# First cross attention: dense 128-row score products with masked copies of K in place of 32-row products

### What does this kernel compute?

```python
def _L0_xattn_ref(kv, q, Wq, bq, Wk, bk, Wv, bv, Wo, bo):   # kv = ctx_1024, q = layernorm(x)
    hd = 8; scale = hd ** (-0.5)
    qh, kh, vh = heads(q @ Wq.T + bq), heads(kv @ Wk.T + bk), heads(kv @ Wv.T + bv)   # (8, 16, 256, 8)
    scores = jnp.einsum('bhqd,bhkd->bhqk', qh, kh) * scale
    mask = jnp.arange(Lkv)[None, :] <= jnp.arange(Lq)[:, None]
    scores = jnp.where(mask[None, None], scores, -jnp.inf)
    attn = jax.nn.softmax(scores, axis=-1)
    out = jnp.einsum('bhqk,bhkd->bhqd', attn, vh)
    return out.transpose(0, 2, 1, 3).reshape(Bb, Lq, Dm) @ Wo.T + bo
```

### Which lines change?

A function of its own, `cross_causal`, takes the place of `cross` for the first cross attention; the second keeps `cross`. Products now use all 128 rows. Q is used as it is stacked, four heads (a quad) to 128 rows. For K there are two rings of three slots of 128 x 1024, zero but for four blocks: rows 32i to 32i+32 hold head i of the quad in columns 256i to 256i+256. These blocks are copied from the K stack by DMA within SBUF, four transfers a quad for each ring; the rest of the slots is cleared once. A look-ahead unit makes 512 columns in one product: four heads' first 128 keys for the first 128 queries (u = 0), or two heads' 256 keys for the other queries (u = 1, 2). VectorE reduces 512 columns, three times a quad. A head's scores by key are one product of 384 columns for the maxima and two of 256 and 128 with the masked K as weight, all on 128 rows. The look-ahead is 6 quads instead of 23 heads, and the selector table is made by a copy instead of transposes. Values, exponentials and tails keep their form.

The core of the diff:

```diff
+        def cross_causal(cx, stats):
...
+            AHEAD = 6
+            QK = 4 * S
+            NCOL = 3 * P
...
+            SEL = own("SEL", H * P, F32R)
+            MT = own("MT", 2 * NCOL, F32R)
+            RING = own("RING", 6 * QK, F32R)
+            KA = [RING[:, u * QK:(u + 1) * QK] for u in range(3)]
+            KB = [RING[:, u * QK:(u + 1) * QK] for u in range(3, 6)]
...
+                    pool.wait_ge(n_("rows_of"), 1)
+                    pool.tensor_copy(SEL[:, :].rearrange("p (h c) -> p h c", h=H),
+                                     over(rows_of.rearrange("p g i -> p (g i)"), P, 2)).then_inc(n_("table"), 1)
+                    for u in range(2):
+                        pool.tensor_copy(KA[u], over(MX[:, 0:1], QK, 2)[:, 0, :]).then_inc(n_("table"), 1)
...
+                    def ahead(n, u):
+
+                        c = quad(n)[2]
+                        wait(pe, "max", 3 * n + u - 2)
+                        if u == 0:
+                            pe.wait_ge(n_(f"ka{n % 3}"), 64 * (n // 3 + 1))
+                            keys = KA[n % 3].rearrange("p (i k) -> p i k", i=4)[:, :, 0:P]
+                            pe.matmul(PS[:, 0, :], QS[:, c:c + P], keys, start=True, stop=True, skip_group_check=True)
+                            last = pe.matmul(PS[:, 0, :], MASK, over(identb[:, :], 4), start=False, stop=True,
+                                             skip_group_check=True)
+                        else:
+                            pe.matmul(PS[:, u, :], QS[:, c + P:c + S], KA[n % 3][:, (u - 1) * 2 * S:u * 2 * S],
+                                      start=True, stop=True, skip_group_check=True)
+                            last = pe.matmul(PS[:, u, :].rearrange("p (x c) -> p x c", x=2)[:, :, P:S], MASK,
+                                             over(identb[:, :], 2), start=False, stop=True, skip_group_check=True)
+                        last.then_inc(n_("A"), 1)
+
+                    def head(h):
+
+                        n, i = divmod(h, 4)
+                        b, g, c = quad(n)
+                        wait(pe, "exp", slot(h) - 2)
+                        if h % H == 0:
+                            pe.wait_ge(n_("exp"), max_slot(b) + 1)
+                        if i == 0:
+                            pe.wait_ge(n_(f"kb{n % 3}"), 64 * (n // 3 + 1))
+                        to = PS[:, 3 + slot(h) % 3, :]
+                        keys = KB[n % 3][:, i * S:(i + 1) * S]
+                        m = (b % 2) * NCOL
+                        pe.matmul(to[:, 0:NCOL], SEL[:, (h % H) * P:(h % H + 1) * P], MT[:, m:m + NCOL],
+                                  start=True, stop=True, skip_group_check=True)
+                        pe.matmul(to[:, 0:S], keys[:, 0:P], QS[:, c:c + S], start=False, stop=True,
+                                  skip_group_check=True)
+                        last = pe.matmul(to[:, S:NCOL], keys[:, P:S], QS[:, c + P:c + S], start=False, stop=True,
+                                         skip_group_check=True)
+                        last = pe.matmul(to[:, 0:NCOL].rearrange("p (x c) -> p x c", c=P)[:, 0:3:2, :], identb[:, :],
+                                         over(MASK, 2), start=False, stop=True, skip_group_check=True)
+                        last.then_inc(n_("S"), 1)
...
+                    keep_busy(12)
+                    for n in range(AHEAD):
+                        for u in range(3):
+                            ahead(n, u)
+                            keep_busy(1)
+                    maxima(0)
+                    for h in range(NH):
+                        b, m = divmod(h, H)
+                        if m == 13 and b + 1 < B:
+                            maxima(b + 1)
+                        head(h)
+                        n = h // 4 + AHEAD
+                        if n < NQ and h % 4 != 1:
+                            ahead(n, (0, None, 1, 2)[h % 4])
+                        if h >= 5 and h % 4 == 1:
+                            for t in range(2):
+                                values((h - 5) // 4, t)
...
+                    def maximum(n, u):
+                        b, g, _ = quad(n)
+                        if g == 0 and u == 0:
+                            wait(dve, "mp", b - 1)
+                        dve.wait_ge(n_("A"), 3 * n + u + 1)
+                        if u == 0:
+                            dve.tensor_reduce(M[b % 2][:, 0, 4 * g:4 * g + 4],
+                                              PS[:, 0, :].rearrange("p (i k) -> p i k", i=4), AX_X, ALU.max)\
+                                .then_inc(n_("max"), 1)
+                        else:
+                            dve.tensor_reduce(M[b % 2][:, 1, 4 * g + 2 * u - 2:4 * g + 2 * u],
+                                              PS[:, u, :].rearrange("p (i k) -> p i k", i=2), AX_X, ALU.max)\
+                                .then_inc(n_("max"), 1)
...
+                    for t_ in KA[2:] + KB:
+                        dve.tensor_copy(t_, over(zero, QK, 2)[:, 0, :]).then_inc(n_("cleared"), 1)
+                    for n in range(AHEAD):
+                        for u in range(3):
+                            maximum(n, u)
...
+                    def banded(ring, name, n):
+
+                        c = quad(n)[2]
+                        for i in range(4):
+                            r = slice(32 * i, 32 * i + 32)
+                            sp.dma_start(ring[n % 3][r, i * S:(i + 1) * S].bitcast(F32), KS[r, c:c + S].bitcast(F32))\
+                                .then_inc(n_(f"{name}{n % 3}"), 16)
+
+                    def keys_ahead(n):
+                        if n == 2:
+                            sp.wait_ge(n_("cleared"), 1)
+                        wait(sp, "A", 3 * (n - 2))
+                        banded(KA, "ka", n)
+
+                    def keys_of(n):
+                        if n == 0:
+                            sp.wait_ge(n_("cleared"), 4)
+                        wait(sp, "S", 4 * (n - 2))
+                        banded(KB, "kb", n)
+
+                    for n in range(3):
+                        keys_ahead(n)
+                    for n in range(3):
+                        keys_of(n)
+                    for n in range(3, AHEAD + 3):
+                        keys_ahead(n)
+                    for n in range(NQ):
+                        if n + AHEAD + 3 < NQ:
+                            keys_ahead(n + AHEAD + 3)
+                        if n + 3 < NQ:
+                            keys_of(n + 3)
...
-        phase(cross, 0, "f0_stats")
+        phase(cross_causal, "f0_stats")
```

More of the change, by code:

```diff
@@ L611, in build, with own, stack_col, spread @@
         NH = B * H
+        def cross_causal(cx, stats):
+            L = 0
+            z = f"y{L}_"
+            n_ = lambda s: sem(z + s)
+            NQ = NH // 4
+            AHEAD = 6
+            QK = 4 * S
+            NCOL = 3 * P
+            def own(name, n, dt=F32):
+                return cx.enter_context(nc.sbuf_tensor(f"{name}{L}", [P, n], dt))
+            QS = own("QS", B * 4 * S, F32R)
+            KS = own("KS", B * 4 * S, F32R)
+            SEL = own("SEL", H * P, F32R)
[3 more added lines that the diff above has]
+            KB = [RING[:, u * QK:(u + 1) * QK] for u in range(3, 6)]
+            parts = [RING[:, 2 * QK + u * 4 * G:2 * QK + (u + 1) * 4 * G].rearrange("p (k a t) -> p k a t", k=2, a=2)
+                     for u in range(2)]
+            cut, at = arena(cx, 6400)
+            MASK = cut(P, BF16)
+            MX = cut(2 * P)
+            MX4 = MX.rearrange("p (t i r) -> p t i r", t=2, i=4)
+            M = [cut(2 * H).rearrange("p (t h) -> p t h", t=2) for _ in range(2)]
+            zero = cut(1)
+            start_of_rest = at[0]
+            rows_of = cut(H).rearrange("p (g i) -> p g i", i=4)
+            hn = [cut(G) for _ in range(NG)]
+            hT = [cut(G) for _ in range(2)]
+            cg = [cut(G) for _ in range(2)]
+            bq = cut(1)
+            wq = cut(D)
+            def stack_col(b, g):
+                return (g * B + b) * S
+            def spread(g, x4, jj):
+                v = VBALL[:, 2 * g:2 * g + 2].rearrange("p b t (x j c) e -> p (b t) x j c e", x=2, j=2)
+                return v[:, :, x4, jj, :, 16 * jj:16 * jj + DH]
+            with nc.Block() as block:
+                @block.gpsimd
+                def _(pool):
+                    values_cleared(pool, range(2), n_("ones"))
+                    pool.wait_ge(n_("hn"), 2)
+                    pool.memset(MX, 0.0).then_inc(n_("zeroed"), 1)
+                    pool.memset(MASK, 0.0).then_inc(n_("zeroed"), 1)
+                    pool.wait_ge(n_("zeroed"), 2)
+                    pool.affine_select(out=MASK, in_=MASK, compare_op=ALU.is_ge, fill=-BIG, base=0,
+                                       pattern=[[1, P]], channel_multiplier=-1).then_inc(n_("table"), 1)
+                    pool.wait_ge(n_("rows_of"), 1)
[3 more added lines that the diff above has]
```

(315 more changed lines are left out.)

### Where does the old version spend its time?

One profiled execution on the slowest core, in us unless ns is written; L12 is line 12 of the kernel. 1 busy time (PEld: TensorE's weight loads), 2 busy tenths in 40 slices (PEclk: granted clock), 3 DMA queues, 4 the chain that ended last, 5 costly groups with the idle time before them and its releaser, 6 DMA issues. The chain is left out here.

```text
span 991.8 us, 19587 instructions
## 1 busy us (share of the span) xinstructions
PE 910.9 (92%) x7818; PEld 524.4 (53%) x7818; DVE 528.3 (53%) x1422; ACT 404.3 (41%) x734; POOL 124.5 (13%) x300
## 2 busy tenths in 40 slices
PE   3789989999998988998986999999989999999996
PEld 2547655555554555554664555555545444444442
DVE  4563645555533497798366466665335034434354
ACT  2343523444444764211534045555536533333310
POOL 4305110000000311461210110010000000000000
PEclk9999999999999999999998999999999999999999
DMA  5000100000000000000010000000013496766777
GB/s 189 1 1 1 43 1 2 1 2 2 1 2 2 1 1 1 0 1 1 1 43 0 1 3 4 4 3 4 3 40 138 95 198 150 166 144 154 158 171 181
DMA packets 12682, 47.35 MB, mean 48 GB/s; under 512 B 1840, under 2 KB 3888, under 8 KB 8496
## 3 DMA queue, kind: packets, MB, share of 16 engines
q1 hardware_dynamic: 12592, 46.10, 19.1%
HBM read 44.52 MB, written 1.57 MB: 46 GB/s over the span
## 5 line engine op out<-in xcount | busy, mean ns | idle before, releaser
L1108 DVE TENSOR_REDUCE AR<-PS 128x3 f32<-128x384 f32 (+1 forms) x256 | 160.0, 625 | 138.7 <-PE PS L974 73.1
L1195 ACT ACTIVATE AR<-PS 128x384 f32<-128x384 f32 (+1 forms) x256 | 139.2, 545 | 146.4 <-PE PS L974 79.8
L1929 PE MATMUL PS<-AR 128*128 128x512 f32 x256 | 126.6, 594 | 4.4 <-DVE AR L1838 4.4
L958 PE MATMUL PS<-KS,QS 32*128 32x256 f32 (+1 forms) x512 | 126.5, 326 | 0.0
L1899 PE MATMUL PS<-AR 128*128 128x512 f32 x256 | 126.2, 592 | 0.0
L938 PE MATMUL PS<-QS,KS 32*128 32x256 f32 (+1 forms) x512 | 119.9, 313 | 4.6 <-ACT AR L1195 3.1
L949 PE MATMUL PS<-MT,SEL 32*128 32x256 f32 (+1 forms) x512 | 120.0, 313 | 0.0
L938 PEld LDWEIGHTS PS<-QS,KS 32*128 32x128 f32 x512 | 74.9, 183 | 69.1 <-issue 38.0
L1838 DVE TENSOR_TENSOR AR<-AR,VA 128x512 f32<-128x512 f32 x64 | 43.9, 692 | 79.8 <-PE PS L1929 48.0
L1929 PEld LDWEIGHTS PS<-AR 128*128 128x128 f32 x256 | 48.2, 190 | 67.3 <-issue 58.1
L958 PEld LDWEIGHTS PS<-KS,QS 32*128 32x128 f32 x512 | 74.9, 183 | 12.7 <-issue 12.7
(11 more groups left out here) (289 smaller groups left out, 1534.1 us busy)
## 6 DMA issues: line engine op xcount, KB each, us to landing
AR<-gates SPq DMA_DIRECT2D x64, 512.0 KB, 6.6
AR<-in_ctxT SPq DMA_DIRECT2D x8, 256.0 KB, 3.2
AR<-in_wup SPq DMA_DIRECT2D x8, 256.0 KB, 4.7
AR<-in_wdown SPq DMA_DIRECT2D x8, 256.0 KB, 6.1
W<-in_wts SPq DMA_DIRECT2D x2, 768.0 KB, 9.5
X<-in_x SPq DMA_DIRECT2D x4, 256.0 KB, 3.6
out_x<-AR SPq DMA_DIRECT2D x4, 256.0 KB, 2.0
RO<-in_rows SPq DMA_DIRECT2D x1, 738.0 KB, 6.8
```

What stands on the lines that cost most here:

```text
L958: pe.matmul(PS[:, a % 3, c0:c0 + KEYS[t]], QS[r:r + 32, bass.ds(stack_col(b, g) + t * P, P)], KS[r:r + 32, bass.ds(stack_col(b, g), KEYS[t])],
L1108: dve.tensor_reduce(M[b % 2][:, :, pos_], PS[:, a % 3, 0:NCOL].rearrange("p (x c) -> p x c", x=NBLK), AX_X, ALU.max).then_inc(n_("max"), 1)
L1195: act.activation(PT[:, h % 8, 0:NCOL], PS[:, 3 + slot(h) % 3, 0:NCOL], ACT.Exp)\
L1929: pe.matmul(acc(c), WD[:, k * P:(k + 1) * P], hw[n % 3], start=False, stop=True, skip_group_check=True).then_inc(m_("down"), 1)
```

### How fast was the old version?

| what | value |
| --- | --- |
| times of three runs | 994.32, 1014.07, 1015.88 us (median 1014.07) |
| profiled execution | 993.54 us |
| its span | 991.8 us |
| TensorE (PE) busy | 910.9 us, 92% of the span |
| VectorE (DVE) busy | 528.3 us, 53% |
| ScalarE (ACT) busy | 404.3 us, 41% |
| PE busy between 200 and 280 us | 77.52 of 80 us |
| mean granted TensorE clock | 0.991 |

### What was expected?

TensorE was taken to set the pace where the change acts, VectorE in the lead-in after it. Heads +2 and -3 us, lead-in -4, transposes -1: -6 us from the profiled 993.5, so 988 us, from 970 to 1,014.

### Faster or slower?

New time over old: 1.0065, so slower.

The kernel after the change takes 1003.43 us (median of 20 runs, 999.27 to 1017.51) beside 1004.3 us before (20 runs, 991.87 to 1015.88). The ratio is 1.0065 with a 95% interval of 1.0036 to 1.0094, taken from undisturbed runs alone: the medians hold disturbed runs too, and more of them before. So the change costs 0.65%, about 6 us. The profiled executions show the same direction: the span is 999.9 us after and 991.8 us before.

The account below looks back on a forecast made before the run.

Parts of the forecast that it names:

- The copies: Copies of K into the rings: some eight heads of time to land, so no wait for them expected.
- The products on TensorE: Steady heads: 0.88 us replace 0.86 us a head, +2 us over 104 heads; last 24 without look-ahead, -3 us.
- the four products: One head's full products of 384, 256, 128 columns and a bf16 mask product of 256: 0.57 us on TensorE.
- The lead-in: Before the first head: 21 us becomes 17 us, VectorE clearing four ring slots, then reducing 18 times 512 columns; -4 us.
- The 1 us forecast for the selector transposes: The selector transposes that the change removes: another -1 us.
- The way to slower that was named: Short float32r products' weights not hidden: 0.21 us each, 0.19 us more a head, 1,012 us; slower by over 2% 0.15.

### Why was the prediction wrong?

The main cause: the kernel waits for the rate at which one queue can issue copies. Where it does not wait, SyncE's queue starts one of the 256 copies of K within SBUF every 0.63 us, so the eight copies that four heads need take 5.1 us, while TensorE uses them up in 4.5 us on average when they are there in time. TensorE therefore waited 23.2 us for the rings, and the change, which is worth 2.4% when the copies keep up, made the kernel 0.65% slower (ratio 1.0065, 1.0036 to 1.0094). With half of the copies issued by GpSimd the kernel took 976.7 us, 0.976 of the time before (0.968 to 0.984).

**The copies: the step that failed.** The prediction said that the copies have eight heads of time to land, "so I expect no wait for them", and put this term at nothing. That reckons with the latency of one copy, and there it was right: a copy landed a median of 1.9 us after its issue. It left out how many copies stand in line. The queue waited only 16.5 us of 174 us for others; the rest it spent on issuing. Three sizes settle what it spends its time on: a copy of 16 KB took it 0.590 us, one of 32 KB 0.591 us and one of 64 KB 0.596 us. Half the bytes in as many copies left TensorE's waits at 22.1 us; half the number of copies with the same bytes, still in one queue, took them to 2.0 us and the kernel to 979.5 us. It is the count that costs, not the data.

The Trainium skill, DMA: Bandwidth & Descriptors, section Rules for kernel authors, says that spreading DMAs over the issuing engines does not raise the bandwidth and "only saves sequencer issue time". By that rule the run with GpSimd as a second issuer gains nothing from its bytes and all from the issue time, and the trace agrees: same bytes, 256 copies landing in a median of 1.8 and 1.9 us, and TensorE's waits down from 23.2 to 3.9 us.

**The price of waiting is more than the wait.** The stage of the heads was 27.3 us longer with one issuing queue than with two (190.9 and 163.6 us). The waits account for 19.3 us (23.2 - 3.9). The rest shows as TensorE being busy for longer, 162.4 us beside 153.9 us, with the same number of products. Part of it is the clock. In the lead-in, the stretch ahead of the first head, it was busy for 17.8 us beside 15.4 us, at a mean granted clock of 0.82 beside 1.00: after 8 idle us it worked from 154 to 160 us at 0.53, close to the lower of its two levels (1.2 of 2.4 GHz). After a wait of 2.1 us in the heads the clock was 0.50 once more, from 230 to 231 us. Another part is the tail of the last product before a wait, which then overlaps with nothing: such a mask product is shown for 0.28 us, where in a full stretch the next product starts 0.04 us after it. At 14 more waits in the heads that makes an estimated 3 us (14 x 0.24). How the rest divides is not shown.

**The products on TensorE: too dear, in the other direction.** The prediction gave 0.57 us for a head's four products and 0.38 us for a look-ahead unit (0.25 + 0.13 us), so 0.88 us of dense products would replace 0.86 us, and the heads would gain about 1 us in all. Measured from the start of one head to the start of the next were 0.47 us for the four products alone and 0.84 us with a unit, so 0.37 us for the unit. The term that was mis-sized is the four products, by 0.1 us a head. Which of them was too dear is not shown, since the distance between two starts is not the cost of one product: the mask product of 256 columns is followed after 0.04 us, the score product of 256 columns after 0.12 us. With the waits gone, the heads fell from 158.1 to 142.9 us, 0.12 us a head.

**The lead-in: right in size, if the copies come.** The prediction saw 4 us less, with VectorE setting the pace. With two queues the lead-in took 20.7 us instead of 24.3 us. But VectorE was busy for only 13.9 us of that, and TensorE spent all of its 3.9 us of waits for the rings there, so that VectorE alone set the pace is not borne out. In the kernel as it was changed the lead-in took 28.5 us, because the fourth quad's copies stood behind twelve others that were not needed yet. Issuing them earlier shortened it to 19.5 us, but the heads then took 8.2 us longer and the kernel stayed at 1002.4 us: with a queue that is the limit, order only moves the wait. The 1 us forecast for the selector transposes cannot be read: the stage starts at 135.2 us before and at 133.2 to 134.7 us in the kernels with the change.

**The sum.** When the copies keep up, the stage is 18.8 us shorter than before, 15.2 us in the heads and 3.6 us in the lead-in, where the prediction had 1 and 4 us. One queue's copies then cost 27.3 us, where it had nothing. The two errors point in opposite directions, so that 1003 us is no further from the predicted 988 us is luck.

**The way to slower that was named** (weights of short float32r products that are not hidden, 0.21 us a product, 0.19 us more a head, 1,012 us) did not come about: the four products of a head took 0.47 us together, less than the 0.57 us forecast without it. The kernel became slower by another way, which was not among those named.

### What carries over to other kernels?

When a change brings many small DMAs, check the rate of the queue beside the latency of one: issues per unit of work times the time from one issue to the next (0.63 us here on SyncE, of which the issue itself is 0.59 us, whatever the size from 16 to 64 KB), against what the consumer needs for that unit. Here that was 5.1 us against 4.5 us for four heads. Another order of the same copies did not help (1002.4 us); half as many copies of twice the size (979.5 us) and a second issuing engine (976.7 us) did, by 2.2 and 2.4% of the time before. A deeper look-ahead was not tried. TensorE lost more than the time it waited: after 8 idle us it worked for 6 us at a granted clock of 0.53.

### What was not expected of the hardware?

SyncE's queue starts copies 0.63 us apart where it does not wait, although one is shown for 0.59 us, so the length of an issue understates its price a little. An issue on GpSimd's queue took a median of 0.496 us, less than the 0.591 us on SyncE's, and its copies landed as soon (1.8 us beside 1.9 us). Doubling the rows and bytes of a copy (32 rows and 32 KB to 64 rows and 64 KB) left its issue time nearly unchanged (0.591 to 0.596 us).
